# Order of start-up conversions, wide column one-hots and a later weight load in a gated cross-attention and expert kernel

**Trace summary.** How to read it: one execution, slowest core, us unless ns; L and a number is a source line. 1 busy time by engine, 2 the same in 40 slices (tenths; PEclk the granted TensorE clock), 3 DMA queues, 4 the chain that set the end, 5 groups by cost and what they waited for, 6 DMA issues and landing times.

```text
span 364.5 us, 6294 instructions
## 1 busy us (share of the span) xinstructions
PE 328.2 (90%) x1566; PEld 238.2 (65%) x1567; DVE 192.5 (53%) x499; ACT 149.0 (41%) x266; POOL 199.4 (55%) x290
## 2 busy tenths in 40 slices
PE   4779999799979989999999998999999999999920
PEld 2254867566767855576766676778777777777710
DVE  2367656995698446866499338333443333443300
ACT  1675754545442264655472542332233232332210
POOL 1636752764354362687657467655565666664331
PEclk9999999989696969999999999999999999999985
DMA  6999469219901735154453653665556656665423
GB/s 203 386 408 431 160 182 367 86 58 304 418 27 61 240 111 172 34 127 87 86 109 62 116 92 85 116 118 85 99 107 116 97 105 108 108 109 110 57 33 54
DMA packets 21763, 53.17 MB, mean 146 GB/s; under 512 B 3728, under 2 KB 3760, under 8 KB 20848
## 3 DMA queue, kind: packets, MB, share of 16 engines
q0 software_dynamic: 8800, 20.64, 31.8%
q1 hardware_dynamic: 12944, 32.31, 24.3%
HBM read 33.74 MB, written 19.21 MB: 145 GB/s over the span
## 4 chain that ended last, share of the span: by engine, by line
PE 47%; DMA 20%; DVE 13%; issue 7%; POOL 5%; ACT 3%; POOLq 1%; SPq 1%; DVEq 1%; ACTq 0%
PE ps_e L1345 19%; DMA out<-plain_ops,scatter_tok 16%; PE ps_a L1241 4%; PE ps_e L1241 4%; PE ps_a L1370 4%; PE ps_t L1249 3%; PE ps_a L1373 2%; DMA rows_sb<-x_rows 2%; DVE hots L555 2%; DMA xT_sb<-x_cols 2%; PE ps_e L1159 2%; PE ps_e L1170 2%; PE ps_a L1365 2%; PE ps_e L1355 2%; POOL probs_xg L1082 1%
## 5 line engine op out<-in xcount | busy, mean ns | idle before, releaser
L1101 POOL DMA_INDIRECT out<-plain_ops,scatter_tok x39 | 63.8, 1635 | 53.2 <-DMA out<-plain_ops,scatter_tok 33.7
L684 DVE SCALAR_TENSOR_TENSOR plain_ops<-plain_ops,probs_xg,ps_e 128x256 f32<-128x256 f32 x39 | 18.7, 479 | 82.0 <-ACT plain_ops L935 79.7
L1082 POOL DMA_INDIRECT probs_xg<-xn_dram,gather_tok x39 | 43.4, 1112 | 32.7 <-POOL gather_tok L1079 28.8
L935 ACT ACTIVATE plain_ops<-ps_e 128x256 f32<-128x256 f32 x39 | 14.9, 383 | 83.2 <-PE ps_e L1345 83.2
L941 ACT COPY plain_ops<-ps_a 128x512 f32<-128x512 f32 x39 | 22.9, 587 | 46.5 <-PE ps_a L1375 26.1
L1345 PE MATMUL ps_e<-w,split_ops 128*128 x137 | 38.3, 395 | 0.0
L1345 PE MATMUL ps_e<-w_hi,split_ops 128*128 x78 | 37.0, 483 | 0.0
L1241 PE MATMUL ps_a<-split_ops 128*128 128x512 f32 x96 | 32.2, 479 | 5.1 <-ACT split_ops L806 2.6
L1345 PE MATMUL ps_e<-split_ops 128*128 x136 | 35.3, 338 | 0.0
L1079 POOL COPY gather_tok<-slot_tok 128x1 int32 (+1 forms) x39 | 32.2, 825 | 4.5 <-DVE blk_e L586 4.4
L1241 PEld LDWEIGHTS ps_a<-split_ops 128*128 128x128 f32 x96 | 20.4, 219 | 14.9 <-issue 4.8
(11 more groups left out here) (176 smaller groups left out, 687.1 us busy)
## 6 DMA issues: line engine op xcount, KB each, us to landing
w<-w SPq DMA_DIRECT2D x5, 2048.0 KB, 12.8
rows_sb<-x_rows SPq DMA_DIRECT2D x8, 512.0 KB, 4.6
xT_sb<-x_cols SPq DMA_DIRECT2D x4, 1024.0 KB, 7.4
out<-rows_sb SPq DMA_DIRECT2D x8, 512.0 KB, 3.0
xn_dram<-rows_sb SPq DMA_DIRECT2D x8, 512.0 KB, 4.8
plain_ops<-ctx_cols SPq DMA_DIRECT2D x4, 512.0 KB, 6.8
w<-w SPq DMA_DIRECT2D x2, 1024.0 KB, 9.6
probs_xg<-xn_dram,gather_tok POOLq DMA_INDIRECT x39, 3.6
```

Of the source, the lines that this page charges most:

```text
L1082: nc.gpsimd.indirect_dma_start(xg[:, buf, :], None, xn_dram[0:rows, :], bass.IndirectOffsetOnAxis(ap=gather_tok[:, buf:buf + 1], axis=0)). ...
L1101: nc.gpsimd.indirect_dma_start(out[0:rows, :], bass.IndirectOffsetOnAxis(ap=scatter_tok[:, par:par + 1], axis=0), y_sb[:, par, :], None, c ...
```

**Old kernel.**

| what | value |
| --- | --- |
| time, median of 3 runs | 364.31 us (364.03 to 367.64) |
| profiled execution, its time and its span | 366.22 us, 364.5 us |
| busy share of the span: TensorE, VectorE, GpSimd, ScalarE | 90%, 53%, 55%, 41% |
| TensorE busy and granted clock, 20 to 30 us | 9.14 of 10 us, 1.00 |
| TensorE busy and granted clock, 70 to 85 us | 13.09 of 15 us, 0.89 |
| TensorE busy and granted clock, 85 to 100 us | 14.18 of 15 us, 0.77 |
| TensorE busy and granted clock, 100 to 115 us | 12.43 of 15 us, 0.84 |
| a 2 MB weight load, median from issue to landing | 12.8 us |
| the chain that ended last, by engine | TensorE 47%, DMA 20%, VectorE 13%, issue 7%, GpSimd 5%, ScalarE 3% |

**Computes.**

```python
query, key = ctx @ Wq.T + bq, ctx @ Wk.T + bk            # (512, 128) for each batch
attention = softmax(query @ key.T)                       # 512 x 512
x = x + tanh(g_xattn) * (layernorm(x) @ attention.T)
h = layernorm(x)
weights = sigmoid(h @ Wg.T)                              # the best 2 of 8 by weights + bias, made to sum to 1
g = silu(h @ W1[e].T) * (h @ W3[e].T) * weight[e]        # for the two experts e of each token
x = x + tanh(g_ffn) * (g @ W2[e].T)                      # summed over the two
```

**Patch.** ScalarE's copy of k now stands ahead of all conversions of `xT` of batch 0, and each conversion stands directly ahead of an exponential. GpSimd's normalisations and `xT_low` of batch 0 alternate, where before the four `xT_low` stood first. `col_hots` is two operations over all eight (k, t) columns in place of eight narrow ones. The first half of `w2` is loaded in the last step behind the stores and the row loads in place of ahead of them, and TensorE waits for it at the first output projection in place of ahead of the first expert. One counter of VectorE's steps goes up by one.

```diff
--- before.py
+++ after.py
@@ -363,13 +363,13 @@
                     sp.wait_ge(k_done, b + 1)
                     own_wait()
                     sp.dma_start(ctx_sb, at(ctx_of, b + 1)).then_inc(ctx_loaded, 16)
-                if last:
-                    sp.dma_start(w2_raw[0][:], w2[:, 0, :]).then_inc(w2_loaded, 16)
                 if first:
                     load_w13(0)
                 else:
                     store_rows(b - 1)
                     store_norms(b - 1, experts_next=last)
+                if last:
+                    sp.dma_start(w2_raw[0][:], w2[:, 0, :]).then_inc(w2_loaded, 16)
                 if not last:
                     sp.wait_ge(xT_lo_ready, T * (b + 1))
                     own_wait()
@@ -550,11 +550,13 @@
 
             def col_hots(b):
 
-                for k in range(TOPK):
-                    for t in range(T):
-                        last = nc.vector.tensor_scalar(col_hot[:, k, t, :], iota_f[:], pos_col[:, k, t:t + 1],
-                                                       val[:, k, t:t + 1], ALU.is_equal, ALU.mult)
-                last.then_inc(onehot_ready, 1)
+                def over_columns(tile):
+                    return tile[:].rearrange("p k t -> p (k t)").unsqueeze(2).broadcast_to([P, TOPK * T, P])
+
+                hot = col_hot[:].rearrange("p k t r -> p (k t) r")
+                then(nc.vector.tensor_tensor(hot, iota_f[:].unsqueeze(1).broadcast_to([P, TOPK * T, P]),
+                                             over_columns(pos_col), ALU.is_equal))
+                nc.vector.tensor_tensor(hot, hot, over_columns(val), ALU.mult).then_inc(onehot_ready, 1)
 
             def add_table(b):
                 dve.wait_ge(table_done, b + 1)
@@ -661,7 +663,7 @@
                 assert steps[0] == (FIRST if first else FULL), steps[0]
 
             FIRST = 2 + T
-            FULL = FIRST + 12 + 5
+            FULL = FIRST + 12 + 5 + 1
             for i in range(T):
                 top(0, i)
                 if i > 0:
@@ -912,12 +914,9 @@
                 normalise(b, 1, first)
 
             evacuate_q(0, True)
-            for t in range(2):
-                xT_high(0, t, True)
             evacuate_k(0)
-            for t in range(2, T):
-                xT_high(0, t, True)
             for i in range(T):
+                xT_high(0, i, True)
                 exponentials(0, i, True)
             for j in range(KN):
                 probsT_high(0, j, True)
@@ -1130,10 +1129,11 @@
                         for u in range(GATHERS):
                             both(j + u, lo + peeled + u, rows)
 
-            for t in range(T):
-                xT_low(0, t)
             for i in range(T):
+                if i > 0:
+                    xT_low(0, i - 1)
                 normalise_probs(0, i)
+            xT_low(0, T - 1)
             batches(pool, step)
             rows = rows_there(0)
             pool.wait_ge(order_ready, 1)
@@ -1305,7 +1305,6 @@
                 for k in range(1, KN):
                     pe.wait_ge(w13_loaded[k], 16)
                 pe.wait_ge(w13_lo_ready, 2)
-                pe.wait_ge(w2_loaded, 16 * 3)
                 logits(b - 1, 2)
                 turn(0, 0)
                 logits(b - 1, 3)
@@ -1360,6 +1359,8 @@
 
 
                 pe.wait_ge(glT_ready, j + 1)
+                if isinstance(j, int) and j == 0:
+                    pe.wait_ge(w2_loaded, 16 * 3)
                 if isinstance(j, int) and j < W2_SPLIT_FROM:
                     for k in range(KF):
                         mm = nc.tensor.matmul(ps_a[par][:], glT[:, k, :], w2_raw[k][:, bass.ds(e * N, N)],
```

**Forecast.** The start, two middle routing stages and hand-over to the experts were taken to decide, TensorE being nearly always busy past 20 us. +2.5 + 0.5 - 1.3 - 1.9 - 0.3 = -0.5 us gave 363.8 us, range 360.0 to 368.0.

**Effect.** The kernel now needs 1.8% more time.

The changed kernel takes 372.54 us (median of 4 runs, 371.61 to 372.67), the kernel before 365.64 us in the same comparison (median of 4, 364.03 to 367.64): 6.9 us more, ratio 1.018 with a 95% interval of 1.0116 to 1.0245. A ratio with its interval is an estimate of its own and need not be the quotient of the two medians beside it. The profiled execution took 372.45 us, with a span of 370.8 us. Executions of the kernel before lay between 361.86 and 370.26 us over all comparisons, so a difference of one or two us is read from an interval and not from one trace.

The account below looks back on a forecast made before the run.

Parts of the forecast that it names:

- the start: Batch 0 before TensorE's transposes: GpSimd waits for the first exponential, so transposes start 2.5 us later; 2.5 us lost.
- the w2 load: Half of w2 loaded beside the first gathers: nothing waits for it, but the first gather may come later; 0.5 us lost.
- the wide one-hots: col_hots as two wide operations: 1.3 and 1.9 us gained in the two looped stages, 0.3 us among the experts.
- strongest way to a slower kernel: TensorE's idle before the transposes doubles, its clock drops there, first col_hots gives nothing back: about 368.5 us.
- the chain of scatters shifts with its start: End of the kernel: the scatter chain moves with its start; no separate size given.

**Why the prediction was wrong.**

No change was forecast, 363.8 us, as a sum of costs at the start (2.5 us) and at the w2 load (0.5 us) against gains of the wide one-hots (3.5 us). The kernel became slower, 372.54 against 365.64 us. The main cause is the later w2 load: put into the kernel before by itself it takes the ratio to 1.0134 (1.0092 to 1.0176), 4.9 of the 6.9 us. From the forecast of 0.5 us faster to the 6.9 us slower measured it is 7.4 us: 4.4 us are the load's term (4.9 in place of 0.5), 3.5 us the gain of the one-hots that did not come, and the start was 0.7 us cheaper than forecast.

**The w2 load: the step that failed.** The forecast said that nobody needs w2 for 20 us after its issue, that the first gather may be delayed, and it put 0.5 us on that. The mechanism was right and the size was about ten times too small. The 2 MB load landed 10.9 us after its issue. The first gather was issued 3.5 us behind it, took 7.73 us in place of 3.4 us and landed 0.3 us behind the load, and TensorE waited 4.24 us for it. With the load put back into its old place in the changed kernel the wait was 0.48 us and the time 369.21 us. With the load held until the first gather had landed the second gather took 8.12 us: it is the overlap that makes a gather slow. The rows for this were in hand: 12.8 us from issue to landing for such a load in the kernel before, its new place ahead of the first gathers, and TensorE ready for the first gather's rows when they came. What was missed is that the thing to price was not who waits for w2 but who shares the DMA engines with it. The Trainium skill says so in "DMA: Bandwidth & Descriptors", section "Issuing engines are not separate DMA queues": transfers that different engines start end up on the same 16 DMA engines and interleave. The trace agrees, with a gather started by GpSimd that went from 3.4 to 7.73 us under a load started by SyncE.

**The delay was kept to the end.** That the chain of scatters shifts with its start held between the two kernels: the first scatter is issued 5.96 us later and the last one 6.02 us later. The chain is not the same length in every run, though: in all eight traces it took 205.8 to 209.0 us from the first issue to the last.

**The wide one-hots, the second step that failed: forecast 3.5 us faster, measured nothing.** These are the two wide VectorE operations in place of eight narrow ones. The duration was nearly right (2.5 us for the pair, 2.3 forecast), and VectorE did become faster. But the step from there to TensorE failed. The three wide operations in a row held up GpSimd, whose `neg_scale` went from 1.24 to 2.30 us in the first looped stage and from 0.27 to 2.30 us in the second, and ScalarE's shift of the rows and then its copies of the probabilities waited for that. TensorE's wait for ScalarE grew from 2.56 to 4.70 us. With the narrow operations put back alone into the changed kernel the stretch from the transposes to the table matmuls became 1.9 us shorter in both looped stages, but the kernel took 373.10 us, no less than with the pair. So the loss was taken back between the two stages. TensorE's clock goes with this: the stretch between them took 23.0 to 23.2 us in the three traces with a granted clock of 1.00 from 85 to 100 us, the changed kernel's among them, and 26.5 us before the change, where it was 0.77. That the pair brings the higher clock is not shown: one kernel with the pair had 0.89 there. The Trainium skill has the hold-up in "SBUF — State Buffer", section "Who interferes with whom": an instruction of VectorE with two inputs in SBUF contends with one of GpSimd that reads SBUF. The trace agrees: the wide operations have two such inputs, and GpSimd's `ln_shift`, the small operation behind `neg_scale`, ended at 75.39 us, just as the last of them did.

**The start: forecast 2.5 us slower, measured 1.8 us.** The new orders of ScalarE and GpSimd for batch 0 put into the kernel before gave a ratio of 1.005 (1.0005 to 1.0094). The argument held: GpSimd waits for the first exponential and then has `xT_low` still to do among the normalisations. The transposes came only 1.34 us later, not 2.5, because TensorE also had k earlier (copied at 11.01 us, not at 11.9 us as forecast). The half clock that the forecast named as its strongest way to a slower kernel did come: after 5.74 us of idling the eight transposes took 1.94 in place of 1.06 us, and the delay grew to 3.36 us by batch 1. Part of it was taken back later. So that 2.5 and 1.8 us lie close is partly luck: the transposes came less late than forecast, the clock added what the sum had left out, and about half was lost on the way.

**What stays open.** Which later stretch takes back half of the start's delay was not tried. With the load put back alone into the changed kernel a ratio of 1.0121 (1.0046 to 1.0195) remained, 4.4 us, of which the start by itself accounts for 1.8 us and the one-hots for none; the intervals overlap, and what else is in it is not shown. The kernel with the load held behind the first gather had a median of 371.91 us; its one trace, of the fastest of its four executions (367.38 us), shows no wait that would explain the slower ones.

**What to carry to other kernels.**

Before a big load is moved, look at what else is in flight in its new place: a small transfer that is issued behind the load may land only when the load does, here 0.3 us after it, and whoever waits for it pays, even where the load itself has 20 us to spare. When work moves between engines, follow every engine that is idle now: the four `xT_low` were free because GpSimd did them while it had nothing else to do. And a faster operation on one engine is a gain only if it holds up no other engine that the next step needs.

**What the runs showed of the hardware.**

- The first gathers, of 128 rows of 2 KB, took 3.3 to 3.8 us from issue to landing in the three kernels without a 2 MB load beside them. Issued 0.7 to 4.2 us behind such a load, a gather took 7.5 to 8.1 us in five kernels, and landed 0.3 to 1.1 us behind the load in each.
- GpSimd's operation on 128 x 2 elements, 0.27 us by itself, took 1.24 us beside one wide VectorE operation and 2.30 us beside three in a row: started during the first of the three, it ended with the second.
- TensorE ran its eight transposes in 1.94 us after it had idled 5.7 us, in all five kernels with the new start; after 2.7 to 2.8 us of idling they took 1.06 us in two kernels, and 1.50 us in the one with the w2 load alone.
